# MLP of a transformer block: fc1's 64-row products in pairs, in two halves of the array's rows

## The edit

The 64 low weights of fc1's last block are now kept in both halves of the partitions of `wr`, where zeros were, and `hx` holds the high tokens of that block in the partitions 64 to 127 (a copy by ScalarE, for passes 1 and 9 by a DMA). In all passes but 0 and 8 the first six tiles of fc1 get their products 1 to 13 one tile after another, each in a bank of its own, and then their 14th products together: 64 rows high, in turn in the upper and the lower half of the array's rows. Where a whole product with `wr` is still used, it now adds low weights times low tokens too. Each pass takes its banks from all eight. Tokens for the next pass are split before the first tile of a pass. The last store goes out in two halves of the columns.

```diff
@@ -267,7 +267,7 @@
 
         g, kt = divmod(j, KT)
         cols = slice(g * FF // 6, (g + 1) * FF // 6)
-        return (self.wh[:, kt, cols], self.wl[:, kt, cols]) if kt < 4 else (self.wm[:, cols], self.wr[0:64, cols])
+        return (self.wh[:, kt, cols], self.wl[:, kt, cols]) if kt < 4 else (self.wm[:, cols], self.wr[:, cols])
 
 
 class FirstThird:
...
@@ -277,6 +277,8 @@
     def __init__(self, S, w0):
         n = slice(0, FF // 6)
         self.wh, self.wl, self.wm, self.wr = w0.wh[:, :, n], w0.wl[:, :, n], w0.wm[:, n], w0.wr[:, n]
+
+        self.hx = [w[64:128, :, FF // 6:FF // 6 + 128] for w in (w0.wl, w0.wh)]
         self.n = n
         self.ld, self.hi, self.lo = S.sems("ld", 2), S.sem("hi"), S.sem("lo")
 
...
@@ -304,8 +306,7 @@
             e.tensor_tensor(self.wl[:, kt, :], w[:, self.n], self.wh[:, kt, :].bitcast(F), ALU.subtract).then_inc(
                 self.lo, 1)
         else:
-            e.tensor_tensor(self.wr[0:64, :], w[0:64, self.n], self.wm[0:64, :].bitcast(F), ALU.subtract).then_inc(
-                self.lo, 1)
+            e.tensor_tensor(self.wr, w[:, self.n], self.wm.bitcast(F), ALU.subtract).then_inc(self.lo, 1)
 
 
 def program(nc, x, cond, W_qkv, b_qkv, W_proj, b_proj, W_fc1, b_fc1, W_fc2, b_fc2, W_ada, b_ada, out):
...
@@ -1814,12 +1814,9 @@
                     e.wait_ge(s_mm, 8 * NCH)
                     e.wait_ge(s_xg, 4 * NCH)
                     e.wait_ge(first.lo, KT)
-                    e.memset(N.wr[64:128, :].bitcast(F), 0.0).then_inc(N.s_z, 1)
-                    e.wait_ge(N.s_z, 1)
                 hi, lo = N.split(n)
-                rows = slice(0, 128 if n < 4 else 64)
                 e.wait_ge(N.s_whi, n + 1)
-                e.tensor_tensor(lo, N.wide[n][rows], hi[rows].bitcast(F), ALU.subtract).then_inc(N.s_wlo, 1)
+                e.tensor_tensor(lo, N.wide[n], hi.bitcast(F), ALU.subtract).then_inc(N.s_wlo, 1)
 
     with nc.Block() as block:
         block.sync(sync)
...
-    def tile(m):
-
-        return pm[m - 4] if 4 <= m < 8 else pf[m % 4]
+    def bank(n, f):
+
+        ring = pf + pm if n == 0 else pf[0:1] + pm + pf[1:4]
+        return ring[f % 8]
+
+
+
+    GROUP = 6
 
     def old_read(e, k):
 
...
@@ -1955,6 +1958,8 @@
             e.wait_ge(s_f1, NT * (n - 1))
             e.dma_start(hh[i][:, :, :].bitcast(F), hth[:, :, rows].rearrange("k p t -> p k t")).then_inc(s_h[i], 16)
             e.dma_start(hl[i][:, :, :].bitcast(F), htl[:, :, rows].rearrange("k p t -> p k t")).then_inc(s_h[i], 16)
+            if i:
+                e.dma_start(hx[i].bitcast(F), hth[4, 0:64, rows].rearrange("p (k t) -> p k t", k=4)).then_inc(s_h[i], 16)
 
         for k in range(W2[0], W2[0] + 4):
             load_w(k)
...
@@ -1963,6 +1968,7 @@
             e.dma_start(gb[:, b, :], b_fc2.partition_broadcast(128)).then_inc(s_c, 16)
         for k in range(W2[0] + 4, W1[1]):
             load_w(k)
+        e.dma_start(hx[1].bitcast(F), hh[1][0:64, 4, :].bitcast(F).rearrange("p (k t) -> p k t", k=4)).then_inc(s_h[1], 16)
...
@@ -1982,50 +1988,81 @@
                 for n2 in range(2):
                     for k in pieces(n, m=2 * t + n2):
                         load_w(k)
+                if y == 4 * NN - 1:
+
+                    e.wait_ge(s_y, 2 * y + 1)
+                    e.dma_start(dst[r0:r0 + 128, 0:HALF], yi[y % 2][:, 0:HALF]).then_inc(s_yo[y % 2], 16)
+                    e.wait_ge(s_y, 2 * y + 2)
+                    e.dma_start(dst[r0:r0 + 128, HALF:C], yi[y % 2][:, HALF:C]).then_inc(s_yo[y % 2], 16)
+                    break
                 e.wait_ge(s_y, 2 * (y + 1))
                 e.dma_start(dst[r0:r0 + 128, :], yi[y % 2][:, :]).then_inc(s_yo[y % 2], 16)
         for i in range(4):
             e.wait_ge(s_w[i], total[i])
         for i in range(2):
-            e.wait_ge(s_h[i], 32)
+            e.wait_ge(s_h[i], (32, 64)[i])
             e.wait_ge(s_yi[i], 32 * NN)
-            e.wait_ge(s_yo[i], 32 * NN)
         e.wait_ge(N.s_hs, 64)
         e.wait_ge(s_hw, 48 * len(WHOLE))
         e.wait_ge(s_c, 64)
+        e.wait_ge(s_yo[0], 32 * NN)
+        e.wait_ge(s_yo[1], 32 * NN + 16)
...
 
     def tensor(e):
+        def bank_free(n, f):
+
+            if f >= 8:
+                e.wait_ge(s_af, NT * n + f - 8 + 1)
+            elif n and 1 <= f < 5:
+                e.wait_ge(s_ug, 8 * (n - 1) + 4 + f)
+            elif n:
+                e.wait_ge(s_af, NT * n)
+
+        def last_products(n):
+            i = n % 2
+            if n == 1:
+                e.wait_ge(s_h[i], 16)
+            for f in range(GROUP):
+                w, c0 = (first.wr, f * 128) if f < 3 else (wr, (f - 3) * 128)
+                if f % 2 == 0:
+                    e.matmul(bank(n, f)[:, :], w[0:64, c0:c0 + 128], hh[i][0:64, 4, :], start=False,
+                             stop=True).then_inc(s_f1, 1)
+                else:
+                    e.matmul(bank(n, f)[:, :], w[64:128, c0:c0 + 128], hx[i], start=False, stop=True).then_inc(s_f1, 1)
+
         for n in range(NN):
             i, half = n % 2, n // NCH
             if n in WHOLE:
                 e.wait_ge(s_hlo, KT * WHOLE.index(n) + KT)
             elif n > 1:
-                e.wait_ge(s_h[i], 32)
+                e.wait_ge(s_h[i], (32, 64)[i])
             for f in range(4 if n == 0 else 0, NT):
-                m = NT * n + f
+                grouped = n % NCH and f < GROUP
                 if n in (0, NCH) and f % 3 == 0:
                     e.wait_ge(s_whi, W1[half] + 5 * (f // 3 + 1) - DONE)
                     e.wait_ge(s_wlo, W1[half] + 5 * (f // 3 + 1) - DONE)
-                if m > 7:
-                    e.wait_ge(s_af, m - 3)
+                bank_free(n, f)
                 if f < 3:
                     pairs = passes(first.wh, first.wl, first.wm, first.wr, hh[i], hl[i],
                                    slice(f * 128, f * 128 + 128), slice(0, CH))
                 else:
                     pairs = passes(wh, wl, wm, wr, hh[i], hl[i], slice((f - 3) * 128, (f - 3) * 128 + 128),
                                    slice(0, CH))
-                for p, (w, a) in enumerate(pairs):
-                    ins = e.matmul(tile(m)[:, :], w, a, start=p == 0, stop=p == 13)
-                ins.then_inc(s_f1, 1)
+                for p, (w, a) in enumerate(pairs[0:13] if grouped else pairs):
+                    ins = e.matmul(bank(n, f)[:, :], w, a, start=p == 0, stop=p == 13)
+                if not grouped:
+                    ins.then_inc(s_f1, 1)
+                if grouped and f == GROUP - 1:
+                    last_products(n)
             for t in range(4):
                 ts = slice(t * 128, t * 128 + 128)
                 for n2 in range(2):
                     m = 8 * n + 2 * t + n2
                     cs = slice(n2 * HALF, (n2 + 1) * HALF)
-                    if m > 3:
+                    if m % 8 < 4:
+                        e.wait_ge(s_af, NT * n + m % 4 + (5 if n == 0 else 2))
+                    else:
                         e.wait_ge(s_ug, m - 3)
-                    else:
-                        e.wait_ge(s_af, m + 5)
                     for f in range(NT):
                         if t == 0 and n2 == 0:
                             if n in (0, NCH):
...
@@ -2059,6 +2096,9 @@
 
         for n in range(NN):
             b = ORDER[n % NCH] // HCH
+            if n + 1 in WHOLE:
+                for kt in range(KT):
+                    low_h(n + 1, kt)
             for f in range(NT):
                 m = NT * n + f
                 for k in early(m):
@@ -2071,8 +2111,6 @@
                 e.tensor_tensor(al[:, f, :], af[m % 2][:, :], ah[:, f, :].bitcast(F), ALU.subtract).then_inc(s_al, 1)
                 for k in pieces(n, f=f):
                     low(k)
-                if 2 <= f < 2 + KT and n + 1 in WHOLE:
-                    low_h(n + 1, f - 2)
             for t in range(4):
                 y = 4 * n + t
                 for n2 in range(2):
...
@@ -2105,10 +2143,15 @@
                 e.wait_ge(s_f1, NT * (n - 1))
                 if n == 3:
                     e.wait_ge(N.s_hs, 64)
+            if kt == 4:
+                e.activation(hx[n % 2], hw_in[64:128, kt, :].rearrange("p (k t) -> p k t", k=4), ACT.Copy)
             e.activation(hh[n % 2][:, kt, :], hw_in[:, kt, :], ACT.Copy).then_inc(s_hhi, 1)
...
 
         for n in range(NN):
             half = n // NCH
+            if n + 1 in WHOLE:
+                for kt in range(KT):
+                    high_h(n + 1, kt)
             for f in range(NT):
                 m = NT * n + f
                 for k in early(m):
...
@@ -2116,12 +2159,10 @@
                 e.wait_ge(s_f1, m + 1)
                 if m > 1:
                     e.wait_ge(s_al, m - 1)
-                e.activation(af[m % 2][:, :], tile(m)[:, :], ACT.Gelu_apprx_tanh,
+                e.activation(af[m % 2][:, :], bank(n, f)[:, :], ACT.Gelu_apprx_tanh,
```

(13 more changed lines are left out.)

## The computation

```python
ada = silu(c) @ W_ada + b_ada
shift_msa, scale_msa, gate_msa, shift_mlp, scale_mlp, gate_mlp = split(ada, 6)
h = modulate(layernorm(x), shift_msa, scale_msa)
x = x + gate_msa * attention(h, W_qkv, b_qkv, W_proj, b_proj)
h = modulate(layernorm(x), shift_mlp, scale_mlp)
mlp = gelu(h @ W_fc1 + b_fc1, approximate=True) @ W_fc2 + b_fc2
x = x + gate_mlp * mlp
```

## Baseline

| | before |
|---|---|
| time, median of 3 runs | 3416.57 us (3416.23 to 3417.3) |
| profiled execution, its own time | 3416.5 us |
| span of the profiled execution | 3414.8 us |
| PE busy | 3404.1 us, 100% of the span |
| DVE busy | 1981.3 us, 58% |
| ACT busy | 1489.4 us, 44% |
| ACT idle before gelu, released by PE | 700.0 us |
| granted TensorE clock | 1.00 |
| last store, issue to landing | 2.1 us |

### Profiler output for the unedited kernel

The page is one execution under the profiler, slowest core; times in us unless marked ns, Lnnn a source line. Parts: engine busy times, 40 slices in busy tenths (PEclk is TensorE's granted clock), DMA queues, the critical chain, the costliest instruction groups (busy, mean ns, idle before and its releaser), DMA issues. The chain is left out here.

```text
span 3414.8 us, 46643 instructions
## 1 busy us (share of the span) xinstructions
PE 3404.1 (100%) x17032; PEld 2281.9 (67%) x17032; DVE 1981.3 (58%) x3591; ACT 1489.4 (44%) x2794; POOL 361.6 (11%) x284
## 2 busy tenths in 40 slices
PE   9999999999999999999999999999999999999999
PEld 7888845545545445445545545547989999898988
DVE  6447577767766766776766766755643333433332
ACT  3322355556555555555555555565531111211110
POOL 0000010111100000010000000015610101000000
PEclk9999999999999999999999999999999999999999
DMA  7553421212111121111212111115741213321211
GB/s 230 177 185 116 152 74 30 65 41 61 38 37 48 31 55 30 47 40 33 55 30 51 34 35 50 31 39 160 269 161 51 80 51 100 119 83 44 81 50 53
DMA packets 131908, 265.89 MB, mean 78 GB/s; under 512 B 17427, under 2 KB 38675, under 8 KB 124770
## 3 DMA queue, kind: packets, MB, share of 16 engines
q1 hardware_dynamic: 131686, 262.91, 25.7%
HBM read 164.50 MB, written 97.26 MB: 77 GB/s over the span
## 5 line engine op out<-in xcount | busy, mean ns | idle before, releaser
L1268 DVE TENSOR_REDUCE q_mx<-b_sp 128x1 f32<-128x512 f32 x1968 | 1196.3, 675 | 228.3 <-PE b_sp L1206 228.3
L1325 ACT ACTIVATE b_pt<-b_st 128x512 f32<-128x512 f32 x2009 | 1013.4, 624 | 441.5 <-PE b_st L1223 434.3
L1236 PE MATMUL b_op<-b_pt,b_vs 128*37 128x512 f32 x4096 | 929.4, 596 | 0.0
L1236 PEld LDWEIGHTS b_op<-b_pt,b_vs 128*37 128x37 f32 x4096 | 223.6, 113 | 567.6 <-issue 440.4
L2119 ACT ACTIVATE d_af<-n_pf,q_mx 128x512 f32<-128x512 f32 x140 | 96.4, 688 | 700.0 <-PE n_pf L2018 699.5
L2036 PE MATMUL d_pm<-d_vh,d_ah 128*128 128x288 f32 x1152 | 339.3, 295 | 0.7 <-DVE d_al L2071 0.7
L2037 PE MATMUL d_pm<-d_vl,d_ah 128*128 128x288 f32 x1152 | 339.4, 295 | 0.0
L2038 PE MATMUL d_pm<-d_vh,d_al 128*128 128x288 f32 x1152 | 339.3, 295 | 0.0
L1391 POOL TENSOR_TENSOR w_oc<-b_oa,b_ob 37x512 f32<-37x512 f32 x127 | 162.8, 1282 | 1589.7 <-DVE b_ob L1301 1583.6
L1206 PE MATMUL b_sp<-q_hh,q_lo 108*128 108x512 f32 x688 | 284.4, 413 | 0.9 <-PEq L1010 0.8
L1223 PE MATMUL b_st<-q_qs,q_ks 110*128 110x512 f32 x697 | 275.7, 397 | 0.0
(11 more groups left out here) (366 smaller groups left out, 4751.4 us busy)
## 6 DMA issues: line engine op xcount, KB each, us to landing
qkh<-a_th SPq DMA_DIRECT2D x72, 256.0 KB, 2.0
qkl<-a_tl SPq DMA_DIRECT2D x72, 256.0 KB, 2.1
d_yi<-y SPq DMA_DIRECT2D x64, 288.0 KB, 3.0
n_oi<-hw SPq DMA_DIRECT2D x12, 1024.0 KB, 5.8
vd<-a_vx SPq DMA_DIRECT2D x8, 1184.0 KB, 6.3
b_vs<-vd SPq DMA_DIRECT2D x32, 296.0 KB, 2.8
a_x<-in_x SPq DMA_DIRECT2D x8, 1152.0 KB, 6.7
ot<-w_oc SPq DMA_DIRECT2D x128, 72.0 KB
```

Of the source, the lines that this page charges most:

```text
L1236: ins = e.matmul(op[64 * a:64 * a + VW, :], vs[h % 2][:, 2 * j + a, :], pt[g % NP][:, a * 512:a * 512 + 512], start=j == 0, stop=j == 7)
L1268: e.tensor_reduce(mx[:, k // 4, k % 4:k % 4 + 1], sp[slot % 4][:, :], AX.X, ALU.max).then_inc(s_mx, 1)
L1325: e.activation(pt[g % NP][:, a * 512:a * 512 + 512], bank(x)[:, :], ACT.Exp, scale=SCALE).then_inc(s_p, 1)
```

## On the chip

New time over old: 0.9985, so close to no change.

| | before | after |
|---|---|---|
| time, median of 22 runs each on one chip | 3416.66 us (3415.68 to 3417.78) | 3411.88 us (3410.95 to 3412.94) |
| profiled execution, its own time | 3416.5 us | 3412.88 us |
| span of the profiled execution | 3414.8 us | 3411.2 us |
| PE busy | 3404.1 us | 3398.5 us |
| ACT busy | 1489.4 us | 1498.0 us |

The change took 4.8 us away, 0.14%: the ratio is 0.9985, with a 95% interval of 0.9979 to 0.9991.

A forecast was written before the change was run, and what follows sets the result against it. The matrix engine bounds all 16 MLP passes. Pairs save 9.7 us, changes of division cost 3 to 5 us, net 5 to 7 us; the last store gives perhaps 0.2 us. Forecast 3411 us, range 3406.5 to 3418.5 us.

The forecast's parts named there:

- The pairs stream side by side: In fc1, the two half-height 14th products of a pair run at once, in 14 passes with three pairs each.
- A pass saves 3 x 0.231 = 0.69 us: In fc1, three pairs replacing six full-height products save 0.69 us a pass, 9.7 us over 14 passes.
- A change between full height and halves costs 0.1 to 0.17 us: Each fc1 group changes the array's division twice, at 0.1 to 0.17 us each, 3 to 5 us for 14 passes.
- weight loads stay hidden: Condition for the pairs' saving in fc1: their weight loads stay hidden; no size of its own.
- The low end: The 0.1 us end of the assumed price per change of the array's division around fc1's groups.
- The array's net gain is 5 to 7 us: Over 14 MLP passes, the pairs' 9.7 us less 3 to 5 us for changes of division leaves 5 to 7 us.
- The last store in halves gives 0.2 us: At the kernel's end, halving the last store, which takes 2.1 us to land, gives perhaps 0.2 us.
- Burst of gelus, early split, banks and the copies are off the path: Around fc1's groups, this work adds no time; VectorE's 7.2 us for six tiles is caught up before fc2.
- The strongest counter-case, row halves behaving as column halves: In fc1, pairs save nothing and 28 changes bring 3 to 8 us, ending near 3422 us; slower overall had 0.08.

## Afterwards

### Why the prediction was right

The time forecast was 3411 us and the measured one 3411.88 us. The main cause of the gain is that two products of half the array's rows stream side by side: it took 4.2 us out of the MLP, and the shorter end of the kernel the other 0.5 us. The mechanism was foreseen; the price of a change between full height and halves was set too low. The steps, one by one:

- **The pairs stream side by side.** Right, and the main cause of the gain. Both products of a pair start in the same 0.01 us, and a pair takes 0.23 us, one place. With the same products at full height, all else as changed, the MLP's stretch from fc2's first product to its last was 896.5 us, as before the change; with the pairs it was 892.3 us.
- **A pass saves 3 x 0.231 = 0.69 us, before the changes of division (between full height and halves) are paid.** Right: the 0.29 us that a pass gained and the 0.40 us of its changes make up the 0.69 us.
- **A change between full height and halves costs 0.1 to 0.17 us.** This term was too small: it is 0.20 us. Full height to halves adds 0.10 us to the last product before it and 0.10 us to the first after it, and the way back does the same (0.33, 0.34, 0.33 and 0.33 us instead of 0.231 us). The low end had counted only one side, the 0.34 us instead of 0.24 us behind attention's pairs in column halves. For 14 passes that is 5.6 us and not 3 to 5 us. The premise that weight loads stay hidden held inside a group, not at a change: there the load started with its product instead of about 0.22 us ahead of it. With all six products in one half of the rows, where nothing overlaps, the kernel shows that price bare: 5.9 us more than with them at full height, 5.6 us of it between fc2's first product and its last. With three groups of one pair a pass instead of one group of three, each group took 0.39 us for its two changes anew, and the kernel 7.8 us more than at full height.
- **The array's net gain is 5 to 7 us.** Too high by the same term (9.7 us less 3 to 5 us; the forecast of 3411 us, 5.6 us under the kernel before, stands for 5.4 us of it): 14 x 0.29 = 4.1 us, and the MLP's stretch became 4.2 us shorter.
- **The last store in halves gives 0.2 us.** Direction right, size too small: from the last store's issue to the end of the span it took 2.8 us before, 2.3 us with the change, and 2.4 us with the halved store alone in the kernel before. A shorter landing (1.8 us instead of 2.1 us) is the larger part; the rest came where the queue's final waits were reordered too, which was not tried alone.
- **Burst of gelus, early split, banks and the copies are off the path.** Right: with all of them in place but the products at full height the stretch was unchanged, at 896.5 us. ScalarE is busy for 8.6 us more, and in the MLP PE never waits for it.
- **The strongest counter-case, row halves behaving as column halves.** It did not come. The rows of attention couldn't carry it: the 0.53 us that it took for a pair of column halves is the last pair of a group, and includes a change. Inside a group such a pair takes 0.43 us, and its operands are plain float32 tiles where fc1's are fp32r, so the figure may be that of the type and not of the halves.

In attention of the kernel before, a group of eight pairs of column halves stands between full products:

```profile
997.93 0.39 PE L1223 MATMUL b_st<-q_qs,q_ks 110*128 110x512 f32 x1
998.25 3.63 PE L1236 MATMUL b_op<-b_pt,b_vs 128*37 128x512 f32 x16
1001.81 0.50 PE L1206 MATMUL b_sp<-q_hh,q_lo 108*128 108x512 f32 x1
```

The last pair starts at 1001.28, so a pair inside takes (1001.28 - 998.25) / 7 = 0.43 us. On the way out the last pair takes 0.53 us and the full product behind it 0.34 us instead of 0.24 us: 0.20 us for the change, on both sides of it. On the way in the trace has 0.32 us instead of 0.23 us and then 0.46 us instead of 0.43 us, about 0.12 us. Halves of the rows turned out to cost 0.20 us both ways, 0.40 us a group where these rows give 0.32 us.

4.1 us from the pairs and 0.5 us from the end make 4.6 us of the measured 4.8 us. That the time came within 0.9 us of the forecast is partly luck: about 1.2 us too much was put on the pairs and 0.3 us too little on the end. The range, 3406.5 to 3418.5 us, held also the case that nothing is gained at all (3416.6 us), so that it held the time says little about the mechanism; the halves against full height say it, 892.3 us against 896.5 us.

The Trainium skill (TensorE: Matmul & The Clock Gate, Why this matters for your kernels) says of a contraction over 32 rows that a single matmul takes as long as one over 128, and that the gain lies in the tiles' running together. The run with all six 64-row products in one half agrees: 0.235 us each, against 0.231 us at 128 rows.

### What to carry to other kernels

Where a product fills half of the array's rows, look for a second one that can use the other half and has a bank of its own, and issue the two back to back: here, with 64 rows and 512 columns of fp32r, a pair took 0.23 us, as one product does. Count the two changes between full height and halves around each group at 0.20 us each. So in this kernel one pair (0.23 us saved) lost, three together gained, and two would about break even (an estimate: 0.46 us saved against 0.40 us). Collect such products from many tiles before changing over. The banks limit how many can be collected, and the elementwise engines have to work off the burst behind the group: here a tile took them 1.06 us and PE 3.2 us.

### What was not expected

The price of a change between full height and halves lies on both sides of it, 0.10 us on the product ahead and 0.10 us on the one behind, the same on the way in and the way out, and the weight load at a change starts with its product instead of about 0.22 us ahead of it. The change is also all that a half-height product costs extra: inside a group, loading weights into the very half that was streaming stayed hidden, at 0.235 us from start to start. Whether column pairs of fp32r operands would take one place as the row pairs do was not tried.
